# A vision tower on eight cores: expert-weight rows sent by SyncE, a reordered opening, and a third attention computed with the keys on the partitions

### What does this kernel compute?

```python
h = tok(x); h = concat([cls, h])                       # 257 tokens, D = 256
h = h + attn0(layernorm(h))                            # decaying causal linear attention, 16 heads of 64
h = h + moe0(layernorm(h))                             # shared + 8 experts, hidden 1024, top 2
h = h + attn1(layernorm(h))                            # causal, softmax over the queries
h = h + moe1(layernorm(h))                             # 16 gated experts, hidden 256, top 4
# attn2: 16 heads of 16
energy = einsum('bqhd,bkhd->bhqk', q, k)
attn = softmax(energy / sqrt(256), axis=-1)            # over the keys
h = h + einsum('bhqk,bkhd->bqhd', attn, v)
# moe2: 32 gated experts, hidden 128, and 8 zero experts, top 6
out = x * zero_w + sum_e w[:, e] * ((silu(gate_e(x)) * up_e(x)) @ Wd_e.T)
h = h + scan3(layernorm(h))                            # selective state space, 512 x 16 states
h = h + moe3(layernorm(h))                             # 8 experts, hidden 1024, top 1
```

### What does the change do?

The input vectors are loaded third and the two large constant tables only after two ring slots; the matrix of 1/256 for the norms is written by VectorE, and parts of ScalarE's and VectorE's opening work come at other places. SyncE, between two loads of the ring, now sends and fetches the rows of all four feed-forward layers; the routing of f1 and f2 is spread differently, VectorE takes over GpSimd's product by the row, and the lags, the number of product buffers and the places of the down weights change. The third attention is new: scores with the queries on the partitions give only the maxima; these are turned and added to an extra row of the query tile (against a row of ones in the key tile). Scores are then computed again with the keys on the partitions, two heads at a time into three pairs of banks, exponentiated straight into the layout of the value product, whose 17th column sums them, and the division comes last.

```diff
-FFNS = [Ffn("f0", 9, 8, False, 8, 9, 2, T, 1, 0, 1, 1), Ffn("f1", 16, 2, True, 16, 16, 4, T, 3, 6, 2, 4),
-        Ffn("f2", 32, 1, True, 40, 33, 6, T, 5, 11, 4, 8), Ffn("f3", 8, 8, False, 8, 8, 1, OWN, 1, 0, 1, 1)]
+FFNS = [Ffn("f0", 9, 8, False, 8, 9, 2, T, 1, 0, 0, 1, 1, 9), Ffn("f1", 16, 2, True, 16, 16, 4, T, 3, 7, 2, 2, 4, 10),
+        Ffn("f2", 32, 1, True, 40, 33, 6, T, 5, 13, 7, 4, 8, 10), Ffn("f3", 8, 8, False, 8, 8, 1, OWN, 1, 0, 0, 1, 1, 8)]
...
-LOADS += [("a2", n, A2_W) for n in range(QUADS)] + FFNS[2].loads()
+LOADS += [("a2v", 0, C * D), ("a2", 0, A2_W)] + FFNS[2].loads()
...
-            def act(self, act):
+            def act(self, act, between=None):
                 for i, c in self.parts:
                     act.wait_ge(sem("ln_cent"), self.n + i)
                     act.activation(SQ[:, :, c], XC[:, :, c], ACT.Square).then_inc(sem("ln_sq"), 1)
+                if between:
+                    between()
...
         def tok_load(eng):
             eng.dma_start(xt, dram["xt"]).then_inc(sem("tok_x"), 16)
             eng.dma_start(wtok, dram["wtok"]).then_inc(sem("tok_w"), 16)
+            eng.dma_start(vecs[:, :], dram["vecs"]).then_inc(sem("vecs_in"), 16)
+        def const_load(eng):
             eng.dma_start(consts[:, :], dram["consts"]).then_inc(sem("const_in"), 16)
-            eng.dma_start(vecs[:, :], dram["vecs"]).then_inc(sem("vecs_in"), 16)
             eng.dma_start(wr_all[:, :, :], dram["wr"]).then_inc(sem("wr_in"), 16)
         def tok_pe(pe):
             pe.wait_ge(sem("tok_zero"), 1)
-            keep_clock(pe, 9, XC[:, 0, 0:P])
+            keep_clock(pe, 19)
             pe.wait_ge(sem("tok_x"), 16)
             pe.wait_ge(sem("tok_w"), 16)
             for d in range(C):
...
                     r = min(P, PF - k * P)
                     mm = pe.matmul(ps[:, 2 + d, 0:D], wtok[0:r, k, d * P:(d + 1) * P], xt[0:r, k, :], start=(k == 0), stop=(k == 2))
             mm.then_inc(sem("tok_ps"), 1)
-            pe.wait_ge(sem("const_in"), 16)
...
+            dve.memset(mean_mat, 1.0 / D).then_inc(sem("tok_zero"), 1)
+            dve.memset(HT[:, :, 0:1], 0.0).then_inc(sem("tok_h"), 1)
             dve.memset(HT[:, :, N:T], 0.0).then_inc(sem("tok_h"), 1)
-            dve.memset(XC[:, 0, 0:P], 0.0).then_inc(sem("tok_zero"), 1)
+            dve.memset(ps[:, 4:6, 0:SCW], 0.0).then_inc(sem("pair_added"), 1)
+            dve.wait_ge(sem("tok_ps"), 1)
+            dve.tensor_copy(HT[:, :, 1:N], ps[:, 2:4, 0:D]).then_inc(sem("tok_h"), 1)
             dve.wait_ge(sem("vecs_in"), 16)
-            cls_column(dve).then_inc(sem("tok_h"), 1)
             decay_dve(dve)
...
+            pe.wait_ge(sem("const_in"), 16)
...
         def decay_act(act):
+            act.wait_ge(sem("ln_eps"), 4)
+            ready_table(act, ACT.Ln)
             act.wait_ge(sem("a0_lg"), 2)
             act.activation(lga[:, 1, :], lga[:, 0, :], ACT.Exp).then_inc(sem("a0_lga"), 1)
             act.wait_ge(sem("a0_lga"), 1)
             act.activation(lga[:, 2, :], lga[:, 1, :], ACT.Ln, bias=1.0).then_inc(sem("a0_lga"), 1)
+        def first_powers(act):
             act.wait_ge(sem("a0_lg"), 4)
-            act.wait_ge(sem("const_in"), 16)
-            powers(act, range(2))
+            powers(act, range(1))
...
+            def residual():
+                for i, c in n0.parts:
+                    dve.wait_ge(sem("a0_rstd"), i + 1)
+                    dve.tensor_tensor(XN[:, :, c], XC[:, :, c], over(rs0[:, 1, c], C), ALU.mult).then_inc(sem("a0_xr"), 1)
+                dve.wait_ge(sem("a0_xr"), 2)
+                for c in range(C):
+                    dve.scalar_tensor_tensor(HT[:, c, 0:N], XN[:, c, 0:N], vec("bO0")[:, c:c + 1], HT[:, c, 0:N], ALU.add, ALU.add).then_inc(sem("a0_res"), 1)
+                dve.wait_ge(sem("a0_res"), C)
...
             tokens(0)
+            residual()
+            dve.wait_ge(sem("a0_zero"), 2)
...
+            def rows(self, sp):
+                self.wait(sp, "cwt", 1)
+                sp.dma_start(self.cw_dram, self.cwt).then_inc(self.sem("rows_out"), 16)
+                self.wait(sp, "rows_out", 16)
                 for i, (a, b, tile) in enumerate(self.chunks):
-                    act.dma_start(tile, self.cw_dram[a:b, :].unsqueeze(0).broadcast_to([P, b - a, self.f.width])).then_inc(self.sem(f"rows{i}"), 16)
+                    sp.dma_start(tile, self.cw_dram[a:b, :].unsqueeze(0).broadcast_to([P, b - a, self.f.width])).then_inc(self.sem(f"rows{i}"), 16)
             def weight_row(self, eng, u):
...
                 f, p, w = self.f, self.p, self.f.width
...
                 cut = f.rows // 2
                 early = al.take(f"{p}rowsa", cut, w)
                 assert al.at <= floor
                 self.hid = [[ar.take(f"{p}hid{s}{x}", f.groups, w, dtype=fr) for x in ("hi", "lo")] for s in range(3)]
-                self.prod = [ar.take(f"{p}prod{s}", f.groups, w) for s in range(f.lag + 4)]
+                self.prod = [ar.take(f"{p}prod{s}", f.groups, w) for s in range(f.lag + 2)]
                 self.sig = [ar.take(f"{p}sig{s}", w) for s in range(2)]
                 late = ar.take(f"{p}rowsb", f.rows - cut, w)
-                first = 2
-                self.chunks = [(0, first, early[:, 0:first, :]), (first, cut, early[:, first:cut, :]), (cut, f.rows, late)]
+                first, second = 1, 4
+                self.chunks = [(0, first, early[:, 0:first, :]), (first, second, early[:, first:second, :]), (second, cut, early[:, second:cut, :]), (cut, f.rows, late)]
...
             def steps_range(self):
-                return range(self.f.units + self.f.lag + 3)
+                return range(self.f.units + self.f.lag + 2)
...
+                return {"f1": (3, 0), "f2": (4, 0)}[self.p]
...
-                    o = s - f.lag - 3
+                    o = s - f.lag - 2
...
                 for s in self.steps_range():
-                    v, l = s - f.lag, s - f.lag - 1
+                    v, r = s - f.lag + f.lead, s - f.lag
                     if s == f.units:
                         ready_table(act, ACT.Ln)
...
-                        if (s, g) == self.out_at:
-                            self.rows_out(act)
-                        if (s, g) == self.in_at:
-                            self.rows_in(act)
                         if g:
                             continue
+                        if 0 <= r < f.units:
+                            self.wait(act, "raws", r + 1)
+                            self.wait(act, "out", r - 2)
+                            act.copy(self.hid[r % 3][0], self.prod[r % len(self.prod)]).then_inc(self.sem("hi"), 1)
                         if 0 <= v < f.units:
                             self.high_dn(act, v, 0)
...
+                for _ in range({"f1": 7, "f2": 9}[self.p]):
                     next(route)
                 for s in self.steps_range():
-                    v, l = s - f.lag, s - f.lag - 2
+                    v, r, l = s - f.lag + f.lead, s - f.lag, s - f.lag - 1
+                    if 0 <= r < f.units:
+                        row = self.weight_row(dve, r)
+                        self.wait(dve, "raw", f.groups * (r + 1))
+                        q = self.prod[r % len(self.prod)]
+                        dve.tensor_tensor(q, q, over(row, f.groups), ALU.mult).then_inc(self.sem("raws"), 1)
+                    if 0 <= l < f.units:
+                        self.wait(dve, "hi", l + 1)
+                        hi, lo = self.hid[l % 3]
+                        dve.tensor_tensor(lo, self.prod[l % len(self.prod)], hi.bitcast(f32), ALU.subtract).then_inc(self.sem("hid"), 1)
                     for g in range(f.groups):
                         if (s, g) == self.turn_at:
                             for _ in route:
                                 pass
-                        if g == 0 and 0 <= l < f.units:
-                            self.wait(dve, "hi", l + 1)
-                            hi, lo = self.hid[l % 3]
-                            dve.tensor_tensor(lo, self.prod[l % len(self.prod)], hi.bitcast(f32), ALU.subtract).then_inc(self.sem("hid"), 1)
+                            self.turned(dve)
...
-                        if s == 0 and g == 0 and self.p == "f1":
-                            next(route)
-                        if v < 0:
-                            next(route, None)
+                        next(route, None)
                         if s + f.ahead < f.units:
                             self.low_up(dve, s + f.ahead, g)
-                        if (s, g) == self.turn_at:
-                            self.turned(dve)
-                        if v < 0:
-                            next(route, None)
-                        if g == 0 and 0 <= v < f.units:
-                            self.low_dn(dve, v, 0)
+                        next(route, None)
+                    if 0 <= v < f.units:
+                        self.low_dn(dve, v, 0)
...
+                if self.p == "f2":
```

(269 more changed lines are left out.)

287 lines of the change are left out of this document (29 added, 258 removed).

### Where does the old version spend its time?

The page is one execution under the profiler, slowest core; times in us unless marked ns, Lnnn a source line. Parts: engine busy times, 40 slices in busy tenths (PEclk is TensorE's granted clock), DMA queues, the critical chain, the costliest instruction groups (busy, mean ns, idle before and its releaser), DMA issues.

```text
span 679.0 us, 15988 instructions; the slowest of 8 cores (669.6 to 679.0 us)
## 1 busy us (share of the span) xinstructions
PE 615.2 (91%) x5333; PEld 570.2 (84%) x5333; DVE 425.9 (63%) x1024; ACT 322.7 (48%) x806; POOL 140.5 (21%) x166
## 2 busy tenths in 40 slices
PE   6899998699999999897899999997798899989997
PEld 5799888699999989786898866787798788878997
DVE  1677757667787467675996267565798547981101
ACT  2823226354364156454655256454465477633341
POOL 0122110002534000001731000000753036660100
PEclk8999899988999999999899999998699999999999
DMA  8613342653333035436214440116743310105930
GB/s 242 228 65 128 127 153 94 251 193 125 135 103 105 3 125 187 173 146 210 99 56 175 155 141 1 63 64 174 273 160 125 125 63 1 64 0 167 281 145 9
DMA packets 14285, 87.17 MB, mean 128 GB/s; under 512 B 1596, under 2 KB 2046, under 8 KB 6142
## 3 DMA queue, kind: packets, MB, share of 16 engines
q1 hardware_dynamic: 12656, 77.90, 33.1%
q10 hardware_dynamic: 1550, 8.26, 4.0%
HBM read 85.95 MB, written 0.20 MB: 127 GB/s over the span
## 4 chain that ended last, share of the span: by engine, by line
PE 68%; DVE 10%; issue 9%; ACT 7%; DMA 5%; ACTq 1%; POOL 0%; DVEq 0%; SPq 0%; POOLq 0%
PE ps L267 29%; PE ps L741 4%; PE ps L1148 4%; PE ps L186 4%; PE ps L400 2%; PE ps L1859 2%; DMA f_rows<-cwt 2%; DVE hb L2006 1%; DMA vecs<-in_vecs 1%; PE ps L439 1%; PE ps L1515 1%; PE ps L1493 1%; PE ps L215 1%; PE ps L1326 1%; PE ps L1302 1%
## 5 line engine op out<-in xcount | busy, mean ns | idle before, releaser
L186 PE MATMUL ps<-consts 128*128 128x128 f32 x382 | 54.4, 283 | 1.7 <-DVE HT L1429 1.6
L186 PEld LDWEIGHTS ps<-consts 128*128 128x128 f32 x382 | 47.9, 194 | 8.8 <-issue 8.5
L1255 POOL TENSOR_TENSOR HT<-HT,f0scaled 128x516 f32<-128x516 f32 x8 | 27.0, 3373 | 106.0 <-DVE f0scaled L1209 105.8
L2006 DVE TENSOR_TENSOR_SCAN hb<-dA,h,ps 128x256 f32<-128x256 f32 x64 | 42.4, 723 | 6.9 <-PE ps L1869 5.0
L1171 ACT ACTIVATE f0raw<-ps 128x516 f32<-128x516 f32 x36 | 21.9, 608 | 51.8 <-PE ps L267 44.9
L1072 POOL TENSOR_TENSOR f2prod<-f2prod,f2rowsa 128x258 f32<-128x258 f32 x16 | 13.3, 867 | 115.8 <-DMA f2rowsa<-f_rows 115.8
L1176 ACT ACTIVATE f3hid<-ps,vecs 128x130 f32<-128x130 f32 x64 | 20.1, 365 | 32.9 <-PE ps L741 32.9
L1859 PE MATMUL ps<-dg,dt 128*128 128x256 f32 x128 | 33.5, 384 | 0.9 <-DVE hb L2006 0.9
L1207 DVE SCALAR_TENSOR_TENSOR f3scaled<-ps,vecs,f3rows 128x130 f32<-128x130 f32 x16 | 4.8, 348 | 44.0 <-PE ps L1148 33.1
L1939 ACT ACTIVATE dA<-d,a3c 128x256 f32<-128x256 f32 x64 | 28.3, 500 | 8.1 <-DVE hb L2006 7.5
L1072 POOL TENSOR_TENSOR f1prod<-f1prod,f1rowsa 128x516 f32<-128x516 f32 x8 | 11.5, 1470 | 98.4 <-DMA f1rowsa<-f_rows 98.4
(11 more groups left out here) (600 smaller groups left out, 2215.6 us busy)
## 6 DMA issues: line engine op xcount, KB each, us to landing
ring<-in_w_f_up SPq DMA_DIRECT2D x33, 1024.0 KB, 5.6
ring<-in_w_f_dn SPq DMA_DIRECT2D x25, 1024.0 KB, 6.7
ring<-in_w_a SPq DMA_DIRECT2D x8, 706.0 KB, 17.2
ring<-in_w_a SPq DMA_DIRECT2D x8, 577.5 KB, 4.5
f2rowsb<-f_rows ACTq DMA_DIRECT2D x1, 2193.0 KB, 20.7
f2rowsa<-f_rows ACTq DMA_DIRECT2D x1, 1806.0 KB, 13.3
ring<-in_w_a SPq DMA_DIRECT2D x4, 384.0 KB, 3.9
f1rowsb<-f_rows ACTq DMA_DIRECT2D x1, 1032.0 KB, 10.5
```

What stands on the lines that cost most here:

```text
L186: pe.matmul(ps[:, bank, 0:P], x, x, start=True, stop=True)
L1255: pool.tensor_tensor(self.h[:, :, 0:w], self.h[:, :, 0:w], self.scaled[u % 2], ALU.add).then_inc(self.sem("added"), 1)
L2006: ins = dve.tensor_tensor_scan(hb3[q % HB][:, i, :], dA3[q % DA][:, i, :], state_in(q)[:, i, :], h03[:, ct, n:n + 1], ALU.mult, ALU.add)
```

### How long did it take before?

| what | value |
|---|---|
| median of three runs | 681.77 us |
| the profiled execution | 680.51 us, its slowest core spans 679.0 us |
| the eight cores | 669.6 to 679.0 us, granted clock 0.969 to 0.982 |
| TensorE matmul, VectorE, ScalarE, GpSimd busy | 615.2, 425.9, 322.7, 140.5 us |
| granted clock, 0 to 20 us | 0.83 (TensorE busy 13.77 of 20 us) |
| 120 to 140 and 140 to 160 us, in f0 | clock 0.88 and 0.87, TensorE 13.82 and 17.81 us |
| 300 to 320 and 320 to 340 us, in f1 | clock 1.00 and 0.91, TensorE 16.98 and 15.52 us |
| a2 | from 380.39 us to the next layer's first norm product at 439.39 us |
| 460 to 480 and 480 to 500 us, in f2 | clock 0.83 and 0.83, TensorE 15.65 and 16.51 us |
| 500 to 520 us, in f2 | clock 1.00, TensorE 19.49, VectorE 19.16 us |
| GpSimd's product by a row, f1 and f2 | 1470 to 1516 ns, 867 to 925 ns |
| VectorE's low part of a 128x512 weight | 681 to 894 ns in f1 |

### Faster or slower?

New time over old: 0.946, so faster.

The kernel after takes 647.23 us (median of four runs, 644.32 to 662.18), the kernel before 681.62 us; the ratio is 0.946 with an interval of 0.938 to 0.954. The profiled execution took 647.76 us, its slowest core spans 646.2 us.

What follows compares the result with a forecast made beforehand. TensorE was taken as mostly full, so its starved stretches and needless work count; -6 -8 -5 -5 -4 = -28, about -26 after something given back to VectorE and SyncE's waits: 656 us, 8 times in 10 within 644 to 668.

Steps and rivals of the forecast that it cites:

- f0, forecast -8: First feed-forward layer: ScalarE issues both row transfers and sits behind the 5.13 us first one; SyncE can wait instead, minus 8 us.
- f2, forecast -9 for the transfers + 4 for the product on VectorE = -5: Third feed-forward layer: starting transfers earlier and reading the first rows alone saves 9 us; VectorE's added products cost 4.
- The fear that VectorE would be the limit in the middle: f2's middle: with the added products VectorE needs about 2.45 us a step against TensorE's 2.15, plus 4 us.
- a2, forecast -4: Third attention: 32 transposes and most of 71 clock keepers go, second scores come in; 55 us against 59, minus 4.
- the terms for sums, final products and bubbles: a2: added sums, final products and three bubbles (maxima to second scores, last exponential, division), counted within 55 us, not sized singly.
- f1, forecast -5: Second feed-forward layer: row transfers stand on the chain; starting them earlier and reading the first rows alone saves 5 us.
- Opening, forecast -6: Before a0: loading input vectors third and moving 1.2 us of powers and 1.5 of residual off the chain gives about 6.
- f3, forecast 0: Last feed-forward layer: its rows do not stand on the chain, so moving their transfers changes nothing, 0 us.

### Why was the prediction right, and where its steps missed?

The forecast was 656 us within 644 to 668; 647.23 us was measured, on the right side and in the range. The gain was 34 us, against 26 forecast. That the sum came so near is in part luck: the third attention gave 9.7 us more than its term, and f1 and the opening 4.6 and 2.8 us less.

- **Main cause.** Two parts of the change carry the gain, each shown alone on the kernel before. With only the row transfers moved from ScalarE's queue to SyncE's, on one die f0 fell from 127 to 128 us to 117 to 119, f1 from 90 to 93 us to 86 to 89 and f2 from 94 to 97 us to 88 to 91, and its median core from 676.0 to 655.5 us. With only the third attention replaced, that stage fell from 63.6 to 49.7 us and the kernel from 683.6 to 670.8 us. These 20.5 and 12.8 us are as much as the whole change gives on the dies' median cores (675.7 and 676.0 us before, 643.0 and 640.9 after). The rest of the change is worth about nothing together, as two of its effects cancel: the opening gains 3 us, and in the whole kernel f1 has lost about 3 of the 3.7 us that the transfers alone gave it; the new wait told below costs it more than that.
- **f0, forecast -8, measured -9.5: right.** ScalarE waited for the first transfer and then issued three more, 4.87 us without work, and TensorE starved behind it (5.17 us of work in 10), then ran at clock 0.87. SyncE, with weights already in the ring, can wait; TensorE stayed full and at clock 1.00 in the 10 us behind the transfers.
- **f2, forecast -9 for the transfers + 4 for the product on VectorE = -5, measured -6.8: near, by two terms that were both too large.** The transfers alone, moved on the old kernel, gave 6 us. The fear that VectorE would be the limit in the middle came true in part only: it was busy for 10.00 and 9.99 of 10 us in the two stretches from 443 to 463 us, and TensorE for 9.48 and 9.18, so 1.3 us were lost there and not 4. f2 still lost more at its end, by the loop told below for f1: with ScalarE's order changed against that loop, f2 took 84 us in place of 88 to 90.
- **a2, forecast -4, measured -13.7: the step that failed is the price of a score.** The forecast left the first 32 scores at their 10.6 us and added a second 32 at 0.33 us each, by a pair of heads that took 0.64 us ahead of a clock keeper (a product made only to keep TensorE at work). But a pair and a quartet cost the same: four heads back to back, each in its own group of 32 rows and its own bank, took 0.65 us to the next product. The first scores kept TensorE busy for 5.7 us and the second for 7.6, 13.3 us in place of 21.2, which is 7.9 of the 9.7 us missed; the other 1.8 lie in the terms for sums, final products and bubbles and aren't separated. With a clock keeper put between the pairs of the first scores the stage grew by 5.8 us, the cost of the keepers in their new places included; with the second scores ordered so that neighbours share two groups, a couple went from 0.72 to 1.14 us and the stage grew by 1.1 us. The Trainium skill's page "TensorE: Matmul & The Clock Gate", in "Part 3: Packing small matmuls — row/col tiling", says that small products in different row groups run side by side in the array; this trace agrees, with 8 records in 0.72 us.
- **f1, forecast -5, measured -0.4: the transfer's stall went, a new wait came.** Before, TensorE was busy for 4.32 us in 316.5 to 326.5; the poorest such stretch about the rows is now 9.14 of 10. The forecast compared busy times of VectorE and missed the order. In the drain, where the last units' down products run alone, VectorE's product by the row released ScalarE's high part of the hidden product, behind which stood the high part of the next down weight, which VectorE needed for the low part ahead of its next product. That loop is 2.69 us a unit; TensorE needs 1.5 (seven units in 10.57 us in the drain of the kernel before). After these pauses the stretch from 343.1 to 353.1 us had clock 0.66. With ScalarE's two parts exchanged, and nothing else, a unit took 1.82 us, f1 83.2 us, f2 84 us and the kernel 634 to 637 us. Giving the product back to GpSimd opened the loop too, but beside GpSimd's product VectorE's low parts took 1.27 to 1.69 us in place of 0.68, and f1 stayed at 88 to 91 us. The Trainium skill's "GPSIMD Engine Reference", section "Specifications", says that GpSimd shares its SBUF interfaces with VectorE, with contention for VectorE's instructions with two SBUF inputs; this trace agrees, as the low parts, with two SBUF inputs, grew and VectorE's product with an input in PSUM kept its 0.47 us.
- **Opening, forecast -6, measured -3.2 to a0's square and 2.6 to its first scan product: the wait for the vectors was mis-sized.** Less the 1.2 and 1.5 us of powers and residual, the forecast leaves some 3 us to be gained from the 9.39 us wait for the vectors. With it out of the way the patch products end the wait, at 11.23 us, where the vectors had landed at 11.84: 0.6 us. Most of the gain is behind them, the powers off the norm's chain and a clock of 1.00 in 12 to 16 us where it was 0.52. The residual's 1.5 us did leave VectorE's chain, but five pairs of powers on ScalarE, 24 to 27 us, now stand on the chain ahead of the first scan.
- **f3, forecast 0, measured +0.3: right.**

### What carries over to other kernels?

An engine that computes should not issue a transfer that depends on another transfer, as it stands still in between (4.87 us here); give both to a queue that has slack, and look there first when a stage shows one gap and a lower clock after it. Price small products by the whole run in which they stand, not by one pair: with 32 rows each, four in four groups cost here what two cost, and a full-height product between the pairs took that away. And when a step moves to another engine, write down the order of both engines and close the loop by hand; busy time didn't show 2.69 us a unit where 1.5 would do.

### What did the runs show of the hardware that was not expected?

- To their end, two products of 32 rows ahead of a full-height one took 0.70 us, four in four groups 0.72 us, four in only two groups 1.14 us.
- The same 128x258 product of split operands took 0.28 us in f2's drain and, after the pause ahead of it, 0.42 us on the slowest core, whose granted clock was 0.53 in 483 to 493 us, near the lower of its two levels, 1.2 GHz. The cores differed, running the same program: in the poorer of the stretches 473 to 483 and 483 to 493 us the clock was 0.50 to 0.60 on five of them and 0.79 to 0.83 on three, and f2 took 87.8 to 90.2 us. On the slowest core:

```profile
482.36 0.28 PE L272 MATMUL ps<-f2hid0hi,f2wd7lo 128*128 128x258 f32 x1
483.80 0.55 PE L272 MATMUL ps<-f2hid1hi,f2wd8hi 128*128 128x258 f32 x1 [1.17 <-DVE f2hid1lo L1034]
484.15 0.42 PE L272 MATMUL ps<-f2hid1lo,f2wd8hi 128*128 128x258 f32 x1
```

- VectorE's reciprocal of 128x257 took 1.77 us, against 0.39 and 0.42 us for the logarithm and the exponential on ScalarE by which the kernel gets the reciprocals of the other half:

```profile
404.05 1.77 DVE L1678 RECIPROCAL rc<-ps 128x257 f32<-128x257 f32 x1 [9.13 <-PE ps L1570]
...
409.53 0.39 ACT L1637 ACTIVATE rc<-ps 128x257 f32<-128x257 f32 x1 [1.67 <-PE ps L1570]
410.01 0.42 ACT L1639 ACTIVATE rc<-rc 128x257 f32<-128x257 f32 x1
```
